# Attention on one core: the six transposes of a pair of images stand between the other products of a step

**Profiler page.** How to read it: one execution, slowest core, us unless ns; L and a number is a source line. 1 busy time by engine, 2 the same in 40 slices (tenths; PEclk the granted TensorE clock), 3 DMA queues, 4 the chain that set the end, 5 groups by cost and what they waited for, 6 DMA issues and landing times.

```text
span 875.6 us, 26478 instructions
## 1 busy us (share of the span) xinstructions
PE 806.5 (92%) x9693; PEld 706.8 (81%) x9694; DVE 433.1 (49%) x1332; ACT 508.5 (58%) x1302; POOL 404.7 (46%) x465
## 2 busy tenths in 40 slices
PE   6999789999999998945989999999999999999994
PEld 5999567767777776624979999999999999999994
DVE  3555598888888884877622222222222222222221
ACT  2565468888888885653645555555555555555550
POOL 2333322222222223430056666666666666666653
PEclk9999689999999999985579999999999999999997
DMA  9430111212000001666013332222223233333332
GB/s 312 139 109 7 50 53 61 65 34 65 10 16 11 16 4 35 220 224 257 8 39 50 48 49 48 47 48 48 48 48 49 49 49 49 49 49 49 49 44 24
DMA packets 44087, 57.51 MB, mean 66 GB/s; under 512 B 7744, under 2 KB 37056, under 8 KB 44000
## 3 DMA queue, kind: packets, MB, share of 16 engines
q0 software_dynamic: 17024, 20.25, 14.7%
q1 hardware_dynamic: 24224, 33.70, 11.8%
q10 hardware_dynamic: 2752, 2.37, 0.9%
HBM read 34.60 MB, written 19.41 MB: 62 GB/s over the span
## 4 chain that ended last, share of the span: by engine, by line
PE 50%; DVE 2%; DMA 2%; issue 1%; POOL 0%; DVEq 0%; POOLq 0%
PE ps_h L1347 30%; PE ps_y L1356 14%; PE ps_h L1324 3%; PE ps_xt_moe L1337 2%; DMA out<-y_sb,dest 1%; DMA x_in<-normed_rows,source_i 0%; POOL out L1113 0%; PE ps_h L1315 0%; DVE running L1165 0%; POOL prob_in L1099 0%; DVE at_row L1198 0%; PE ps_h L1316 0%; DVE work L1141 0%; DVE first L1144 0%; DVE work L1179 0%
## 5 line engine op out<-in xcount | busy, mean ns | idle before, releaser
L1347 PE MATMUL ps_h<-x_t,w_tile 128*128 128x128 f32 x2432 | 285.7, 276 | 0.0
L1347 PEld LDWEIGHTS ps_h<-x_t,w_tile 128*128 128x128 f32 x2432 | 279.5, 193 | 0.1
L1245 DVE TENSOR_TENSOR hidden_t<-gated,ps_h 128x512 f32<-128x512 f32 x76 | 52.2, 687 | 248.9 <-PE ps_h L1347 248.9
L1289 ACT ACTIVATE w_tile<-W 128x1024 f32 x152 | 152.4, 1049 | 25.9 <-issue 25.9
L1356 PE MATMUL ps_y<-W,hidden_t 128*128 x608 | 143.7, 379 | 0.0
L1113 POOL DMA_INDIRECT out<-y_sb,dest x76 | 123.3, 1622 | 31.0 <-issue 24.1
L1283 ACT ACTIVATE x_t<-ps_xt_moe 128x256 f32<-128x256 f32 x76 | 29.1, 383 | 176.2 <-PE ps_xt_moe L1337 176.2
L1099 POOL DMA_INDIRECT prob_in<-prob_rows,prob_at x76 | 76.9, 1012 | 92.7 <-DVE weight L1254 85.0
L1356 PEld LDWEIGHTS ps_y<-W,hidden_t 128*128 128x128 f32 x608 | 109.8, 190 | 11.8
L601 POOL TENSOR_TENSOR store<-store,inv_sum 128x144 f32<-128x144 f32 (+2 forms) x66 | 44.2, 698 | 118.7 <-DVE inv_sum L810 118.7
L1069 POOL DMA_INDIRECT x_in<-normed_rows,source x74 | 78.6, 1062 | 26.6 <-issue 22.1
(11 more groups left out here) (170 smaller groups left out, 1348.6 us busy)
## 6 DMA issues: line engine op xcount, KB each, us to landing
W<-w SPq DMA_DIRECT2D x24, 512.0 KB, 5.2
W<-patches SPq DMA_DIRECT2D x19, 384.0 KB, 6.5
out<-store SPq DMA_DIRECT2D x35, 128.0 KB, 1.8
normed_rows<-store SPq DMA_DIRECT2D x35, 128.0 KB, 1.7
c_swap<-c_t SPq DMA_DIRECT2D x32, 69.8 KB, 2.1
rows<-txt ACTq DMA_DIRECT2D x3, 512.0 KB, 20.0
prob_in<-prob_rows,prob_at POOLq DMA_INDIRECT x76, 2.3
out<-y_sb,dest POOLq DMA_INDIRECT x76, 3.8
```

Of the source, the lines that this page charges most:

```text
L1245: dve.tensor_tensor(hidden_t[1 - par][:, :, :].rearrange("p c t -> p (c t)"), gated[:, :], ps_h[1 - par][:, 1, :], ALU.mult).then_inc(hidd ...
L1289: last = act.activation(w_tile[par][:, k, :], W12[k][:, bass.ds(expert * (2 * HID), 2 * HID)], ACT.Copy)
L1347: mm = pe.matmul(ps_h[1 - par][:, half, c * P:(c + 1) * P], w_tile[1 - par][:, k, half * HID + c * P:half * HID + (c + 1) * P], x_t[1 - pa ...
```

**Old kernel.**

- time, median of 3 runs: 879.52 us (877.17 to 881.55)
- time of the profiled execution: 877.28 us
- its span: 875.6 us
- TensorE matmul, busy over the span: 806.5 us (92%)
- ScalarE, busy over the span: 508.5 us (58%)
- VectorE, busy over the span: 433.1 us (49%)
- transposes of the turns, matmuls (L727 into `ring` from `store`): 396, 282 ns each
- copies of the turns (L632): 192, 481 ns each

**Reference program.**

```python
def _L0_attn_ref(x, W_dq, W_uq, q_ln_g, q_ln_b, W_dkv, W_ukv, kv_ln_g, kv_ln_b, W_o):
    cq = _layernorm(x @ W_dq, q_ln_g, q_ln_b)
    Q = cq @ W_uq
    ckv = _layernorm(x @ W_dkv, kv_ln_g, kv_ln_b)
    KV = ckv @ W_ukv
    K, V = (KV[..., :D], KV[..., D:])
    ...
    scores = jnp.einsum('bqhd,bkhd->bhqk', q, k) / math.sqrt(float(DH))
    mask = jnp.tril(jnp.ones((S, S), dtype=scores.dtype))
    scores = scores * mask
    scores = jnp.where(scores == 0, -jnp.inf, scores)
    attn = jax.nn.softmax(scores, axis=-1)
    out = jnp.einsum('bhqk,bkhd->bqhd', attn, v).reshape(B, S, D)
    return out @ W_o.T
...
h = h + _L0_attn_ref(_layernorm(h, axis=-1), ...)
```

**Patch.** The turns and their copies are put in another order in each step, the banks of the ring are dealt out in the new order, and the waits follow.

- TensorE before: project(0), scores, turn 0, project(1), times_v, turn 1, values, turns 2 to 5.
- TensorE after: project(0), scores, turns 0 and 1, project(1), turn 2, times_v, turn 3, values, turns 4 and 5.
- ScalarE copies in the same order as TensorE produces.
- The sums of `times_v` are now the fourth use of the ring in a step, not the second. `times_v` waits for `pt_copied` to reach 6m + 9 while there is a pair to turn in the step (m is s-4, so these are the copies of turns 0, 1 and 2 of this step), and 6m + 6 before.

```diff
         def turned_bank(s, r):
-            return ring[(7 * s + (r + 1 if r else 0)) % 2]
+            return ring[(7 * s + (r + 1 if r > 2 else r)) % 2]
 
         def sums_bank(s):
-            return ring[(7 * s + 1) % 2][:, 0:4 * SLOTS * ROWS].rearrange("p (i u q) -> p i u q", i=2, u=DK)
+            return ring[(7 * s + 3) % 2][:, 0:4 * SLOTS * ROWS].rearrange("p (i u q) -> p i u q", i=2, u=DK)
...
                 if active(3):
                     copy_turned(0)
+                    copy_turned(1)
                 if active(0):
                     copy_projected(1)
+                if active(3):
+                    copy_turned(2)
                 if active(4):
...
                 if active(3):
                     m = s - 3
-                    copy_turned(1)
+                    copy_turned(3)
                     act.wait_ge(v_done, m + 1)
...
-                    for r in range(2, 6):
+                    for r in range(4, 6):
                         copy_turned(r)
...
                     if r == 0:
                         pe.wait_ge(probs_ready, m + 1)
-                        after(pe, pt_copied, 6 * m - 1)
-                    elif r == 2:
+                    if r == 4:
                         after(pe, o_copied, m)
                     else:
-                        pe.wait_ge(pt_copied, 6 * m + max(r - 1, 1))
+                        after(pe, pt_copied, 6 * m + (r - 1 if r < 3 else r if r == 3 else r - 1))
...
                 def times_v():
                     m = s - 4
                     pe.wait_ge(v_copied, m + 1)
-                    pe.wait_ge(pt_copied, 6 * m + 6)
+                    pe.wait_ge(pt_copied, 6 * m + (9 if s - 3 < NP else 6))
...
                 if active(3):
                     turn(0)
+                    turn(1)
                 if active(0):
                     project(1)
+                if active(3):
+                    turn(2)
                 if active(4):
                     times_v()
                 if active(3):
-                    turn(1)
+                    turn(3)
                     values()
-                    for r in range(2, 6):
-                        turn(r)
+                    turn(4)
+                    turn(5)
```

**Estimate beforehand.** TensorE was taken to bound the attention step: a new wait of about 1.0 us, less 0.1 overlap and the removed 0.32 to 0.4, gave 0.57 a step, 16 us over 28 full steps, hence 895.5 us (889 to 901).

**After the run.** New time over old: 1.0194, so slower.

| kernel | median, us | range | ratio to the kernel before, 95% interval |
|---|---|---|---|
| before | 878.84 | 877.17 to 881.55 | |
| changed | 896.13 | 893.94 to 898.5 | 1.0194 (1.0155 to 1.0234) |

The account below looks back on a forecast made before the run.

Parts of the forecast that it names:

- The bound: Attention step of 7.21 us: TensorE sets it, working almost without a gap, with one regular wait of 0.32 us.
- What is removed: Before turns 4 and 5: TensorE's wait for ScalarE's copies of turns 2 and 3 goes, 0.32 us, perhaps worth 0.4.
- What is added: Ahead of times_v: TensorE stands still about 1.0 us for ScalarE's copy of turn 2, less 0.1 for overlapping copies.
- A step grows by 0.57 us: Each full attention step: longer by 0.5 to 0.7 us, likeliest 0.57, as ScalarE doesn't catch up.
- 28 full steps give 16 us: All full attention steps together: 14 to 20 us more, likeliest 16.
- The steps at the end, without project(1), lose little: Last few attention steps, without project(1): they lose little; no size given.
- The strongest way to the other side: At times_v: it begins right behind turn 2, saving 28 times 0.3 to 0.4 us; about 869 us; faster by over 0.5%: 4%.

**Why the prediction was right, and where it was not.**

The main cause is one number in one semaphore wait. `times_v` (the product of the turned softmax with the values) waits until ScalarE has copied turn 2 (the third of the step's six groups of transposes), although its PSUM bank needs only the copies of turns 0 and 1. TensorE stands still for 0.91 us in each full step, a step that holds every kind of work. With the wait one copy shorter and nothing else touched, the kernel took 867.12 us against 896.13, and a step 6.80 us against 7.82. The kernel before had 7.21: the new order saves 0.41 us a step and the wait costs 1.02. About 3 of the 29 us are a lower clock of TensorE in the last steps, as told below.

**The bound: TensorE sets the step.** Right. TensorE executes in the order in which it is given its products, and so does ScalarE, so a wait on either holds up the work that stands behind it: with the old order and a wait of 1.03 us put ahead of `times_v`, the mean step grew by 1.05 us, from 7.26 to 8.31. The Trainium skill, PSUM — Partial Sum Buffer, section "Engine vs sequencer instructions", states of the order that ScalarE's queue is strictly first in, first out, and that matmuls start and complete in program order. The traces agree with it: no later product passes the waiting `times_v`.

**What is removed: the wait of 0.32 us ahead of turns 4 and 5 for ScalarE's copies, worth 0.3 to 0.4.** Right, and nearer 0.4. The changed kernel shows no such wait, and with the new wait one copy shorter the step is 6.80 us, 0.41 less than the 7.21 before.

**What is added: a wait of about 1.0 us, less 0.1.** Right. The forecast put 2.12 us on ScalarE's side, from the start of project(1) (the second half of the projections) to the end of the copy of turn 2, against about 1.09 of TensorE's own work, and took off 0.1 for the overlap of copies. Measured in the changed kernel: 0.80 us to the first copy (302.54 less 301.74), then 0.70 until turn 2's copy starts, as the copies overlap by 0.14, then 0.50, then 0.14 until `times_v` starts: 2.14 us. The hand-over of 0.14, which the forecast left out, is as long as the overlap, and the two cancel. TensorE has 0.68 us for project(1) meanwhile (302.42 less 301.74) and 0.48 for turn 2 (forecast as 0.41; measured from its start to that of `times_v` where the wait is one copy shorter). That leaves 0.98 us against a forecast of about 0.9. The profile calls 0.91 of it idle, since it models the matmuls' ends.

**A step grows by 0.57 us.** Right for a regular step: 7.82 against 7.21 is 0.61.

**28 full steps give 16 us.** Somewhat too much. The 27 steps whose length can be read (steps 4 to 30) grew by 14.6 us in all (7.80 against 7.26 in the mean), where 27 times the forecast 0.57 is 15.4. Two steps of the kernel before were long already, 7.97 and 7.70 us: between products TensorE had gaps of 0.2 to 0.6 us there that the profile puts down to nothing it shows ("issue"). The changed kernel's steps are all between 7.78 and 7.82 us.

**The steps at the end, without project(1), lose little.** Wrong. This is the step of the forecast that failed. From the last step with project(1) to the output stage, the kernel before takes 29.99 us and the changed one 34.74, 4.75 more. One regular step's 0.6 is part of it, and about 4.1 us remain. Three things make them up. The new order itself costs about 0.5 us here: with the wait one copy shorter this stretch takes 30.1 us, though its one full step is 0.4 shorter than before. `times_v` still waits 0.67 us for the copy of turn 2, which adds 0.6 us in the two steps ahead of the fall told next: its starts stand 6.43 and 6.56 us apart, against 6.19 and 6.16 with the shorter wait. And TensorE's clock falls, which goes with the remaining 3.0 us. The table by stretches of the changed kernel's end (stretch, its length, then busy time and instructions of each engine, granted clock, DMA share, GB/s):

```profile
341.00:345.00 4.00, 3.06 (x82) 2.37 (x83) 3.97 (x9) 2.47 (x9) 2.02 (x3) 1.00 0.01 2
345.00:349.00 4.00, 2.24 (x42) 1.65 (x45) 1.90 (x5) 2.30 (x5) 1.02 (x3) 0.83 0.00 0
349.00:353.00 4.00, 4.00 (x57) 2.90 (x49) 0.00 (x0) 1.85 (x7) 0.87 (x2) 0.50 0.02 4
353.00:357.00 4.00, 3.25 (x75) 1.97 (x74) 0.00 (x0) 2.23 (x5) 0.00 (x0) 0.82 0.00 0
```

The granted clock is the number after GpSimd's count. It falls from 1.00 to 0.50, that is from 2.4 to 1.2 GHz. The fall lies in the stretch from 345 to 349 us, whose mean is 0.83 and in which TensorE was busy for 2.24 us of 4. TensorE's timeline there:

```profile
344.93 0.81 PE L729 MATMUL ring<-ident,store 128*24 128x128 f32 x6 [0.44 <-ACT W L632]
346.84 0.55 PE L729 MATMUL ring<-ident,store 128*69 128x128 f32 x3 [1.09 <-ACT W L632]
348.05 2.15 PE L752 MATMUL ring<-W,v_sb 69*32 69x72 f32 x64 [0.67 <-ACT W L632]
350.13 0.82 PE L729 MATMUL ring<-ident,store 128*24 128x128 f32 x3
...
356.02 1.21 PE L752 MATMUL ring<-W,v_sb 69*32 69x72 f32 x64 [0.67 <-ACT W L632]
```

The 64 products of `times_v` take 2.15 us instead of 1.21, and from one `times_v` to the next pass 7.97 us. The same steps with the wait one copy shorter:

```profile
317.76 0.83 PE L729 MATMUL ring<-ident,store 128*24 128x128 f32 x6 [0.56 <-POOL store L601]
319.88 0.55 PE L729 MATMUL ring<-ident,store 128*69 128x128 f32 x3 [1.29 <-ACT W L632]
320.36 1.21 PE L752 MATMUL ring<-W,v_sb 69*32 69x72 f32 x64
...
325.33 1.21 PE L752 MATMUL ring<-W,v_sb 69*32 69x72 f32 x64
```

The same two `times_v` stand 4.97 us apart, and the clock is 1.00 throughout. With turn 2 copied first, where `times_v` also waits 0.67 us in these steps, the clock fell to 0.50 as well and the last stretch took 34.5 us. In the kernel before and in the old order with the added wait, which is met early in these steps, it stayed at 1.00. So 3.0 us of the end lie between these two starts, most of them slowed work behind the fall. That the new waits caused the fall agrees with these five traces, one of each kernel, but it wasn't tested by itself and is not shown.

That the total of 895.5 us came within 1 us of the 896.13 measured is thus in part luck, since misses offset each other: the forecast has about 1 us too many in the full steps and about 4 too few at the end, and 1.7 us less were measured outside these steps, where the change makes no difference that the traces show; runs of one kernel differ by more (877.17 to 881.55). The spans account for it: 0.8 us less before step 4, 14.6 more in steps 4 to 30, 4.75 more in the last stretch, 0.9 less behind it, together 17.7 (893.3 less 875.6).

**The strongest way to the other side: ScalarE is early enough for times_v to begin right behind turn 2, and only the removed wait counts, 869 us.** ScalarE is not early enough in the changed kernel. But `times_v` right behind turn 2 is what the kernel with the shorter wait has, 0.48 us from start to start, and it takes 867.12 us.

**What to carry to other kernels.**

When buffers are dealt out in a new order, derive each wait from the use that last held the same buffer: one count too many gives right results as well, and cost 29 us here. Where two engines execute in fixed orders, price a wait as the other engine's work from the common start to the awaited copy, less one's own work meanwhile; the difference is paid in full if nothing else in the step has slack. And look at the first and last steps of a pipeline apart: they have less work to hide a wait behind, and a thin stretch can cost the clock as well.

**What the runs showed of the hardware.**

In the last steps of the attention TensorE's granted clock fell from 1.00 to 0.50 without any long silence of the engine: in the rows above, the idle times around the fall are 0.44, 1.09 and 0.67 us. From 344.93 us to the slow `times_v` at 348.05 its only work was nine transposes.

The Trainium skill, TensorE: Matmul & The Clock Gate, section "Part 4: PE-mode transpose", states that transposes don't count for the clock as other busy time does. These rows agree with it but don't prove it, as no run varied the share of transposes alone.

What decides whether the clock falls stays open. The kernel with the shorter wait had the same nine transposes alone, with a longest idle time of 1.29 us among them, and kept 1.00. It had its `times_v` right behind them, where the changed kernel waited another 0.67 us. With ScalarE copying turn 2 first, the idle times were again 0.44, 1.09 and 0.67 us, and the clock fell at the same place.
